# The second product of a mixture of experts: from f32 to three f32r products, with the low parts formed on GpSimd

**Trace summary.** How to read it: one execution, slowest core, us unless ns; L and a number is a source line. 1 busy time by engine, 2 the same in 40 slices (tenths; PEclk the granted TensorE clock), 3 DMA queues, 4 the chain that set the end, 5 groups by cost and what they waited for, 6 DMA issues and landing times.

```text
span 796.4 us, 27206 instructions
## 1 busy us (share of the span) xinstructions
PE 742.3 (93%) x10932; PEld 670.8 (84%) x10932; DVE 619.6 (78%) x1736; ACT 440.2 (55%) x1080; POOL 302.4 (38%) x413
## 2 busy tenths in 40 slices
PE   5788998999999999999999999999999999998876
PEld 5477786989899898989899898988989898987766
DVE  3636589697887979697887979788797969788664
ACT  5375766556556646566565655565664656443211
POOL 1203314362434435263433526253343526243334
PEclk9799999999999999999999999999999999999899
DMA  9400201312213031312213031312303131223312
GB/s 189 145 22 3 35 9 29 89 22 74 49 48 77 22 93 18 86 33 63 60 42 79 19 89 23 82 41 55 70 23 90 18 85 35 58 49 89 70 49 73
DMA packets 124525, 45.88 MB, mean 58 GB/s; under 512 B 75248, under 2 KB 123504, under 8 KB 124272
## 3 DMA queue, kind: packets, MB, share of 16 engines
q1 hardware_dynamic: 124400, 44.14, 23.6%
HBM read 39.65 MB, written 4.46 MB: 55 GB/s over the span
## 4 chain that ended last, share of the span: by engine, by line
PE 53%; DVE 23%; issue 7%; ACT 6%; DMA 4%; POOL 3%; SPq 3%; POOLq 0%; DVEq 0%; ACTq 0%
PE PS L468 8%; PE PS L577 6%; PE PS L388 6%; PE PS L390 6%; PE PS L389 6%; PE PS L528 4%; DVE HB L1003 3%; PE PS L458 3%; DVE mxA L850 3%; DVE smA L870 3%; DVE HB L1005 3%; PE PS L515 2%; PE PS L444 2%; DVE e_gt L985 2%; DVE e_gt L981 2%
## 5 line engine op out<-in xcount | busy, mean ns | idle before, releaser
L1101 POOL TENSOR_TENSOR HB<-HB,CB 128x256 f32<-128x256 f32 x192 | 139.1, 733 | 244.6 <-DVE HB L1005 163.7
L759 ACT ACTIVATE HB<-PS 128x256 f32<-128x256 f32 (+1 forms) x208 | 78.5, 388 | 114.9 <-PE PS L577 99.4
L577 PE MATMUL PS<-w2s,HB 128*128 128x128 f32 (+1 forms) x832 | 126.7, 286 | 6.6 <-POOL HB L1101 6.0
L388 PE MATMUL PS<-x_hi,w_hi 128*128 128x256 f32 (+1 forms) x416 | 126.2, 303 | 2.8 <-DVE HB L1005 2.4
L577 PEld LDWEIGHTS PS<-w2s,HB 128*128 128x128 f32 (+1 forms) x832 | 109.4, 194 | 20.8 <-POOL HB L1101 10.8
L390 PE MATMUL PS<-x_lo,w_hi 128*128 128x256 f32 (+1 forms) x416 | 117.6, 283 | 0.0
L389 PE MATMUL PS<-x_hi,w_lo 128*128 128x256 f32 (+1 forms) x416 | 117.5, 282 | 0.0
L1003 DVE SCALAR_TENSOR_TENSOR HB<-HB,PS 128x256 f32<-128x256 f32 (+1 forms) x208 | 85.0, 409 | 41.1 <-ACT HB L759 40.1
L1121 POOL TENSOR_TENSOR DA<-DA,rA 128x512 f32<-128x512 f32 x64 | 68.7, 1079 | 84.4 <-DVE rA L873 84.4
L1005 DVE SCALAR_TENSOR_TENSOR HB<-PS,HB 128x256 f32<-128x256 f32 (+1 forms) x208 | 88.2, 424 | 7.2
L1082 POOL TENSOR_TENSOR rs<-ve,half 128x2 f32<-128x2 f32 x48 | 33.3, 694 | 145.9 <-DVE ve L824 145.6
(11 more groups left out here) (136 smaller groups left out, 1665.1 us busy)
## 6 DMA issues: line engine op xcount, KB each, us to landing
CB<-comb_dram SPq DMA_DIRECT2D x128, 96.0 KB, 2.7
CB<-comb_dram SPq DMA_DIRECT2D x128, 64.0 KB, 2.6
CB<-comb_dram SPq DMA_DIRECT2D x128, 32.0 KB, 2.4
xin<-in_x SPq DMA_DIRECT2D x16, 128.0 KB, 2.4
cin<-in_ctx SPq DMA_DIRECT2D x16, 128.0 KB
xres<-in_x_hba SPq DMA_DIRECT2D x32, 64.0 KB, 2.5
z_dram<-zc SPq DMA_DIRECT2D x32, 64.0 KB, 3.3
zr<-z_dram SPq DMA_DIRECT2D x32, 64.0 KB, 2.1
```

Of the source, the lines that this page charges most:

```text
L388: mm(o, w_hi, x_hi, start=True, stop=False)
L577: last = mm(bank_of("c_dn", 0)[:, t * E:(t + 1) * E], HB[c % 3][0:m, t * P:(t + 1) * P], w2s[0:m, c, :], start=(c == 0 and t == 0), stop=( ...
L759: func(HB[c % 3][0:m, :], bank_of("c_gu", c)[0:m, 0:TG], ACT.Tanh, scale=0.5)\
L1101: nc.gpsimd.tensor_tensor(HB[c % 3][:], HB[c % 3][:], CB[:, c, :], ALU.mult)\
```

**Starting point.**

- Time, median of 3 runs: 797.48 us (797.36 to 799.45)
- The profiled execution's own time, and its span: 798.5 us, 796.4 us
- PE (TensorE matmul): 742.3 us, 93%
- PEld (TensorE weight load, overlaps PE): 670.8 us, 84%
- DVE (VectorE): 619.6 us, 78%
- ACT (ScalarE): 440.2 us, 55%
- POOL (GpSimd): 302.4 us, 38%
- Chain that ended last: PE 53%, DVE 23%, issue 7%, ACT 6%, DMA 4%, POOL 3%

**Task.**

```python
def _L0_ffn_ref(hidden_states, gate_w, gate_bias, w1, w2, w3, ws1, ws2, ws3):
    ...
    g = jnp.einsum('nh,eih->nei', x, w1)
    u = jnp.einsum('nh,eih->nei', x, w3)
    hact = jax.nn.silu(g) * u * combine[:, :, None]
    y = jnp.einsum('nei,ehi->nh', hact, w2)
    shared = jnp.einsum('ni,hi->nh', jax.nn.silu(x @ ws1.T) * (x @ ws3.T), ws2)
    return (y + shared).reshape(b, s, h)
```

**Patch.** The second product becomes three f32r products, of high and low parts of `w2` and of the hidden chunk, with `w2` as the stationary operand; the sum then has the features as rows, so it is copied to SBUF by ScalarE (`yT`) and transposed by two TensorE instructions (step `c_yT`) before the residual is added. The high part of the hidden chunk is a copy to f32r on ScalarE (`c_h`), the low part a subtraction on GpSimd (`c_lo`). `w2` is split once at the start, from a staging area in `CB`. The orders of all engines and the PSUM banks are set anew, and `LAG`, the number of extra iterations, goes from 4 to 5.

```diff
-LAG = 4
+LAG = 5
...
+        h_hi, h_lo = ([sb(f"{name}{n}", [P, TG], F32R) for n in range(3)] for name in ("h_hi", "h_lo"))
+        yT = sb("yT", [P, TG])
...
             def c_dn(c, g):
                 m = P if c < NC - 1 else NI
-                if c < NC - 1:
-                    pe.wait_ge(pool_h, (NC - 1) * g + c + 1)
-                wait_banks(pe, g, [("c_gu", c)] if c == NC - 1 else [], [("c_dn", 0)] if c == 0 else [])
+                pe.wait_ge(act_h, NC * g + c + 1)
+                wait_banks(pe, g, [], [("c_dn", 0)] if c == 0 else [])
+                o = bank_of("c_dn", 0)[:, 0:TG]
+                mm(o, w2_hi[0:m, c, :], h_hi[(NC * g + c) % 3][0:m, :], start=(c == 0), stop=False, skip_group_check=True)
+                mm(o, w2_lo[0:m, c, :], h_hi[(NC * g + c) % 3][0:m, :], start=False, stop=False, skip_group_check=True)
+                pe.wait_ge(lo_h, NC * g + c + 1)
+                mm(o, w2_hi[0:m, c, :], h_lo[(NC * g + c) % 3][0:m, :], start=False, stop=(c == NC - 1),
+                   skip_group_check=True).then_inc(pe_dn, 1)
+
+            def c_yT(n, g):
+                wait_banks(pe, g, [("c_dn", 0)], [("c_yT", 0)])
                 for t in range(NPAIR):
-                    last = mm(bank_of("c_dn", 0)[:, t * E:(t + 1) * E], HB[c % 3][0:m, t * P:(t + 1) * P],
-                              w2s[0:m, c, :], start=(c == 0 and t == 0), stop=(c == NC - 1),
-                              skip_group_check=True)
-                last.then_inc(pe_dn, 1)
+                    last = tr(bank_of("c_yT", 0)[:, t * P:(t + 1) * P], yT[:, t * P:(t + 1) * P], ident[:])
+                last.then_inc(pe_yT, 1)
...
                 act.wait_ge(pe_gu, NC * g + c + 1)
                 if due(NC * g + c - 2):
+                    act.wait_ge(lo_h, NC * g + c - 2)
+                func(HB[(NC * g + c) % 3][0:m, :], bank_of("c_gu", c)[0:m, 0:TG], ACT.Tanh, scale=0.5)\
+                    .then_inc(act_gu, 1)
+
+            def c_h(c, g):
+
+                m = P if c < NC - 1 else NI
+                if c < NC - 1:
+                    act.wait_ge(pool_h, (NC - 1) * g + c + 1)
+                else:
+                    wait_read(act, "c_gu", c, g)
+                if due(NC * g + c - 2):
                     act.wait_ge(pe_dn, NC * g + c - 2)
-                func(HB[c % 3][0:m, :], bank_of("c_gu", c)[0:m, 0:TG], ACT.Tanh, scale=0.5)\
-                    .then_inc(act_gu, 1)
+                copy(h_hi[(NC * g + c) % 3][0:m, :], HB[(NC * g + c) % 3][0:m, :]).then_inc(act_h, 1)
+
+            def c_yT(n, g):
+                act.wait_ge(pe_dn, NC * (g + 1))
+                if due(g):
+                    act.wait_ge(pe_yT, g)
+                copy(yT[:], bank_of("c_dn", 0)[:, 0:TG]).then_inc(free("c_dn", 0), 1)
...
+            def c_lo(c, g):
+
+                m = P if c < NC - 1 else NI
+                pool.wait_ge(act_h, NC * g + c + 1)
+                nc.gpsimd.tensor_tensor(h_lo[(NC * g + c) % 3][0:m, :], HB[(NC * g + c) % 3][0:m, :], h_hi[(NC * g + c) % 3][0:m, :].bitcast(F32),
+                                        ALU.subtract).then_inc(lo_h, 1)
```

More of the change, by code:

```diff
@@ L56 @@
     "sync": """
-        a_ln.0 c_cb.0-4 c_cb.1-4 c_cb.2-4 b_write.0-2 c_cb.3-4 c_cb.4-4 b_back.0-2 b_ln.0 a_s.0 b_write.1-2
-        b_back.1-2 c_out.0-4""",
+        a_ln.0 c_cb.4-5 b_write.0-3 b_write.1-3 b_back.0-3 b_back.1-3 c_cb.0-4 b_ln.0-1 c_cb.1-4 a_s.0
+        c_cb.2-4 c_out.0-5 c_cb.3-4""",
     "tensor": """
-        c_gu.1-4 b_o.0-3 b_zt.1-3 c_ct.0-4 a_pv.1-1 b_o.1-3 b_t.2-2 b_t.3-2 c_gu.2-4 a_xT.0 a_pr.0-1
-        b_pv.0-2 c_xT.0-3 a_qk.0 a_qk.1 a_qk.2 a_qk.3 c_lg.0-3 c_gu.3-4 c_gu.4-4 a_qk.4 c_gu.5-4 a_qk.5
@@ L62 @@
[L62 to L65, removed]
-    "scalar": """
[L67 to L71, removed]
@@ L72 @@
-    "vector": """
[L73 to L77, removed]
+        c_dn.11-5 a_xT.0 a_pr.0-1 b_t.2-2 c_gu.2-4 c_dn.12-5 a_qk.0 a_qk.1 c_yT.0-5 c_xT.0-3 b_t.3-2 a_qk.2
@@ new lines @@
+        c_lg.0-3 a_qk.3 c_gu.3-4 c_gu.4-4 a_qk.4 a_qk.5 a_qk.6 a_qk.7 b_pv.0-2 a_s.0 b_xT.0-1 c_gu.5-4
+        c_dn.0-4 c_dn.1-4 a_v.0 c_gu.6-4 c_dn.2-4 c_gu.7-4 c_dn.3-4 a_s.1 b_qk.0-1 a_v.1 a_t.0 a_t.1
+        c_dn.4-4 c_gu.8-4 c_gu.9-4 c_gu.10-4 c_dn.5-4 c_dn.6-4 c_gu.11-4 c_dn.7-4 a_v.2 b_zt.0-2 b_v.0-1
+        a_pv.0 b_s.0-1 c_ct.0-3 c_dn.8-4 a_v.3 c_gu.12-4 b_o.0-2 b_zt.1-2 c_gu.0-3 a_t.2 c_dn.9-4 c_dn.10-4
+        a_t.3 b_t.0-1 b_t.1-1 a_pv.1 b_o.1-2 c_gu.1-3""",
+    "scalar": """
+        c_h.12-5 c_gu.1-4 b_s.2-2 a_xT.0 b_t.2-2 c_gu.2-4 c_yT.0-5 b_s.3-2 a_qk.0 a_qk.1 c_xT.0-3 b_t.3-2
+        c_lg.0-3 c_h.0-4 c_h.1-4 a_qk.2 c_gu.3-4 a_qk.3 a_qk.4 c_h.2-4 c_gu.4-4 a_qk.5 a_qk.6 a_qk.7
+        b_xT.0-1 c_gu.5-4 c_h.3-4 c_h.4-4 a_s.0 a_s.1 c_gu.6-4 c_gu.7-4 c_h.5-4 c_h.6-4 b_qk.0-1 a_v.0 a_t.0
+        a_v.1 a_t.1 c_gu.8-4 c_h.7-4 a_s.2 c_gu.9-4 c_gu.10-4 a_s.3 c_h.8-4 b_zt.0-2 a_v.2 b_v.0-1 c_gu.11-4
+        a_zt.0 a_zt.1 c_h.9-4 c_ct.0-3 c_h.10-4 a_v.3 c_gu.12-4 b_zt.1-2 b_s.0-1 c_h.11-4 a_t.2 b_s.1-1
+        a_t.3 c_gu.0-3 b_t.0-1 b_t.1-1 a_zt.2 a_zt.3""",
@@ new lines @@
+    "vector": """
+        c_gu.4-5 c_route.4-4 b_pv.0-3 c_route.5-4 a_s.0-1 a_s.1-1 c_gu.5-5 a_t.0-1 c_gu.6-5 a_t.1-1 c_gu.7-5
+        c_route.6-4 a_s.2-1 a_s.3-1 c_gu.8-5 c_gu.9-5 c_route.7-4 c_gu.10-5 a_t.2-1 c_route.8-4 a_t.3-1
+        c_gu.11-5 b_s.0-2 b_s.1-2 c_gu.12-5 a_ln.0 b_o.0-3 b_s.2-2 a_norm.0 c_gu.0-4 b_o.1-3 c_ln.0-3 a_xT.0
+        c_gu.1-4 b_s.3-2 a_pr.0-1 a_pr.1-1 c_norm.0-3 b_ln.0-1 c_gu.2-4 c_out.0-5 b_norm.0-1 c_xT.0-3
+        c_route.0-3 c_route.1-3 c_route.2-3 c_gu.3-4 c_route.3-3""",
@@ L78 @@
     "gpsimd": """
-        a_t.2-1 a_t.3-1 a_s.0-1 a_ln.0 c_ln.0-3 c_gu.0-4 c_gu.1-4 c_gu.2-4 b_ln.0-1 c_gu.3-4 c_gu.4-4
-        c_gu.5-4 c_gu.6-4 c_gu.7-4 a_t.0 c_gu.8-4 a_t.1 b_kbd.0-1 c_gu.9-4 b_kbd.1-1 c_gu.10-4 c_gu.11-4
-        b_xT.0-2""",
+        c_gu.2-5 c_lo.1-5 b_xT.0-3 c_lo.2-5 c_gu.3-5 c_gu.4-5 c_lo.3-5 c_lo.4-5 c_gu.5-5 a_t.0-1 c_gu.6-5
+        a_t.1-1 c_lo.5-5 c_gu.7-5 c_lo.6-5 b_kbd.0-2 c_lo.7-5 c_gu.8-5 b_kbd.1-2 c_lo.8-5 c_gu.9-5 c_gu.10-5
+        a_t.2-1 c_lo.9-5 c_gu.11-5 c_lo.10-5 a_t.3-1 a_ln.0 c_lo.11-5 c_lo.12-5 a_s.0-1 c_ln.0-3 c_gu.0-4
@@ L82 @@
+        c_gu.1-4 b_ln.0-1 c_lo.0-4""",
 }
-LAG = 4
+LAG = 5
 BANKS = {
[4 rows of a table removed]
[4 rows of a table added]
 }
@@ L135, in decoder_layer @@
         w13_in = sb("w13_in", [P, 2, FR + NI])
-        w2s = sb("w2s", [P, NC, E])
+        w2_hi, w2_lo = sb("w2_hi", [P, NC, E], F32R), sb("w2_lo", [P, NC, E], F32R)
         ident, identb = sb("ident", [P, P]), sb("identb", [P, P], BF16)
@@ L220, in decoder_layer @@
         pe_gu = sem("pe_gu"); act_gu = sem("act_gu"); dve_p1 = sem("dve_p1")
-        pool_h = sem("pool_h"); pe_dn = sem("pe_dn")
+        pool_h = sem("pool_h"); pe_dn = sem("pe_dn"); act_h = sem("act_h"); lo_h = sem("lo_h")
+        pe_yT = sem("pe_yT"); act_w2 = sem("act_w2"); dve_w2 = sem("dve_w2")
         s_free = [sem(f"s_free{k}") for k in range(8)]
         s_zw = [sem("s_zw0"), sem("s_zw1")]; s_zr = [sem("s_zr0"), sem("s_zr1")]
-        N_W, N_WP, N_WREST, SPREAD = 5, 6, 3, 6
-        CB_MASK, CB_LOWER = (NC - 1) * P, (NC - 1) * P + HU * SEQ
+        N_W, N_WP, N_WREST, SPREAD = 5, 6, 4, 6
+        CB_MASK, CB_LOWER, CB_W2 = (NC - 1) * P, (NC - 1) * P + HU * SEQ, (NC - 1) * P + HU * SEQ + NE * NE
         comb_dram = nc.dram_tensor("comb_dram", [GROUPS, NE, NPAIR, P], F32, kind="Internal").ap()
@@ L314, in _ @@
             sp.dma_start(w13_in[:].rearrange("p a n -> p (a n)"), w13).then_inc(s_w13, 16)
-            for dst, src in ((gw[:], gate_w), (gb[:], gate_b), (w2s[:].rearrange("p c e -> p (c e)"), w2)):
+            for dst, src in ((gw[:], gate_w), (gb[:], gate_b), (CB[:].rearrange("p c t -> p (c t)")[:, 0:(NC - 1) * E], w2[:, 0:(NC - 1) * E]),
+                             (CB[:].rearrange("p c t -> p (c t)")[:, CB_W2:CB_W2 + E], w2[:, (NC - 1) * E:NC * E])):
                 sp.dma_start(dst, src).then_inc(s_wrest, 16)
@@ L367, in c_out @@
             def c_out(n, g):
-                wait_read(sp, "c_dn", 0, g)
+                wait_read(sp, "c_yT", 0, g)
                 for t in range(2):
@@ L584, in _ @@
                     "b_t": b_t, "b_pv": b_pv, "b_zt": b_zt, "b_o": b_o, "c_xT": c_xT, "c_lg": c_lg,
-                    "c_ct": c_ct, "c_gu": c_gu, "c_dn": c_dn}
+                    "c_ct": c_ct, "c_gu": c_gu, "c_dn": c_dn, "c_yT": c_yT}
             def walk(step, n, g):
@@ L627, in weights_13 @@
                 pe.wait_ge(s_wrest, 16 * N_WREST)
+                pe.wait_ge(act_w2, 2)
+                pe.wait_ge(dve_w2, 2)
             first_time = {("a_qk", 0): weights_qk, ("a_qk", JU): weights_qk_rest, ("a_v", 0): weights_v,
@@ L764, in _ @@
                     "c_xT": c_xT, "c_lg": c_lg, "c_ct": c_ct,
-                    "c_gu": c_gu}
+                    "c_gu": c_gu, "c_h": c_h, "c_yT": c_yT}
             def walk(step, n, g):
@@ L783, in weights_13 @@
```

(26 more changed lines are left out.)

**Predicted.** TensorE was taken to bound the steady part: 797.5 us less 28 saved in 16 groups, plus 4 for stalls and 5 at the ends, gave 778.5 us; 778 us expected, 8 times in 10 between 762 and 798.

**Outcome.** The kernel needs nearly the same time, 0.46% less.

| | median, us | runs |
|---|---|---|
| before | 798.47 (795.53 to 800.28) | 8 |
| after | 794.76 (792.21 to 796.92) | 8 |

The ratio of after to before is 0.9954 (95% interval 0.9938 to 0.9971): faster by 3.7 us, half a per cent, where some 19 us were forecast. The profiled executions took 798.5 and 792.2 us; their spans are 796.4 and 790.4 us, 6.0 us apart.

A forecast was written before the change was run, and what follows sets the result against it.

The forecast's parts named there:

- ScalarE at 73% and GpSimd at 70%: Steady part: with 13 copies and 13 subtractions added per group, both engines stay below TensorE in busy share.
- the sum: The prediction's total for the whole kernel: 797.5 - 28 + 4 + 5 = 778.5 us.
- A saving of 0.16 us a chunk, 1.8 us a group net: Second product: three f32r products replace four f32 passes; 2.0 us a group less 0.24 us for transposes, 28 us in all.
- That time taken from TensorE comes off the end, in all 16 groups: TensorE bounds the steady part, so its saving shortens the kernel if other engines keep up; 28 us in 16 groups.
- 5 us lost at the ends: Kernel's end: longer chain, extra transpose and its copy exposed; start: w2 splitting before the first product; 5 us together.
- 4 us for stalls of the chunk's chain: First to second product: chain grows 1.1 us and two handovers, HB held until its low part; 4 us allowed.
- the way to the other side: GpSimd lets the three HB buffers run out; TensorE stands 2.3 us more a group, 37 us; about 806 us; slower 0.16.

**Why the prediction was wrong.**

**The main cause.** The f32r products with all that they need, low parts aside, gained nothing against the old f32 product in the same orders, and the low parts that GpSimd forms for them cost 14.7 us by the medians (1.6%, some 13 us, by the ratios to the kernel before), most of it where they stand beside the routing and make its small instructions on VectorE wait; the 3.7 us that were measured are what the new orders and banks, with freer tiles, had left over. With the new orders, nine tiles for the hidden chunks in place of three and the old f32 product the kernel took 779.7 us; with the f32r products but without the low parts 780.1 us; with all of the change 794.8 us; and without the low parts of the first three of 13 chunks 782.2 us, while three others left out gave 793.4 us. In the trace `pmx`, an instruction of the routing on 128x16 elements, takes 668 ns after the change and 176 ns before it, and again 176 ns where those three are left out. In the last three groups together the routing's instructions last 31.3 us with the change, 24.3 us without low parts. Not all of the cost is shown to be of this kind: with subtractions of the same size on constants, for which no other engine waits, the routing's instructions lasted 27.0 us and the kernel still took 788.6 us; what costs the rest there was not found out.

The Trainium skill states such a contention in "SBUF — State Buffer", section "Who interferes with whom": "A DVE instruction with two SBUF inputs contends with a GpSimd instruction that reads SBUF". The trace agrees: 668 against 176 ns for `pmx`, and a larger instruction with one input from PSUM, the first silu step on a chunk, kept its time: median 410 ns after and 411 ns before, and none of its 208 took more than 424 ns in either kernel, though 54 of them started, in the change, with 0.1 us or more of a GpSimd instruction still to run.

**That ScalarE at 73% and GpSimd at 70%, both below TensorE, keep up.** This is the step that failed most. Engines were added up one by one, by the instructions that each was given. The shares themselves were, if anything, too high: from 200 to 600 us ScalarE came to 72% and GpSimd to 63% (a group had been taken as 41 us long, where it was 45.5 us). But VectorE, to which the sum gave nothing, got no instruction in the steady part and yet needed more time there, 40.4 us a group against 38.1 us before and 38.0 us when the low parts were left out (366.4, 334.9 and 346.8 of 400 us, in periods of 44.1, 45.5 and 43.8 us). The change made VectorE's instructions wait for GpSimd's, which no share of busy time shows beforehand.

**A saving of 0.16 us a chunk, 1.8 us a group net.** Mis-sized. The f32 passes were priced at 0.97 us / 8 = 0.12 us, but that time ends with one load's whole length; from start to start they are 0.111 us. The f32r products are 0.118 to 0.12 us apart, not 0.11 us. That leaves about 0.09 us a chunk, 1.1 us a group, 0.9 us after the transposes. Measured by runs it was less still: 44.2 us a group with the f32 product and TensorE busy without a gap, 43.8 us with the f32r products and no low parts, where TensorE stood 2.4 of 400 us. That is some 4 us over the ten periods, and the later start of group 6 (187.5 against 182.8 us) takes them back.

**That time taken from TensorE comes off the end, in all 16 groups.** Wrong twice. At most the ten or eleven periods in the middle can be set by TensorE, which was busy 391 of 400 us there before; in the last 162 us of the change, by the chain of waits, GpSimd's two instructions on a chunk lead with 10.5 and 10.0%, ahead of any single line of TensorE's. And after the change it did not set even the middle alone: one of the three products left out, 1.5 us of TensorE's time in each group, shortened the period by 0.3 us. What else holds the period at 43.8 us there was not settled.

**5 us lost at the ends.** The direction was right, the size too small (6.7 us in the last stretch and 0.8 us at the start against the kernel before), and the reason was only partly the one given. Against the same orders with the f32 product the last stretch is 10.7 us longer (161.8 against 151.1 us); without the low parts it is 151.3 us, so it is theirs, not the extra transpose's and its copy's. The start is 4.4 us longer (187.2 against 182.8 us); the splitting of `w2` takes 1.8 us on ScalarE and 2.0 us on VectorE ahead of the experts' first product, which is about that much, but no run took it out alone.

**4 us for stalls of the chunk's chain, and the way to the other side, that the three HB tiles run out.** TensorE did not stand longer in the middle: it is busy 392.6 of 400 us after and 391.2 us before. A tile is held until its low part is formed, but before it was held until its second product, and ScalarE's tanh, which waited 44.6 us for that from 200 to 600 us, waits 2.1 us for the low parts. The tiles did bind in the kernel before: nine in place of three made it about 5 us faster. The 806 us of the other side also left out the 5 us at the ends, which the sum has.

**The new orders and banks.** The sum gave them nothing. With the old product and nine tiles they gave 17.5 us, of which the tiles alone gave 5 us; the period went from 45.5 to 44.2 us with both and only to 45.4 us with the tiles. That the change came out faster at all is due to them, so the direction was right by luck, for a reason that was not in the prediction. What within the orders gains the time was not separated.

**What to carry to other kernels.**

When work is moved to GpSimd, look at what VectorE does at that moment: here small instructions with both inputs in SBUF then lasted until GpSimd's ended (0.67 in place of 0.18 us), and a chain of them, the routing, was the costliest neighbour. Read the cost of a pipelined instruction from start to start, never as a group's time over its count. A change that also brings a new order should be split by running the new order with the old work, since either half may hide the other.

**What was not expected of the hardware.**

VectorE's small instruction did not slow down by a share: it ended with GpSimd's, some 0.03 us after it. In the changed kernel 15 of 16 `pmx` started while GpSimd was at work and took 661 to 671 ns; the one that did not took 175 ns.

An f32 pass of 128 columns and an f32r product of 256 columns follow each other at nearly the same spacing in these traces, 0.111 us and 0.118 to 0.12 us, so that four of the one cost only a quarter more than three of the other (0.44 against 0.36 us).
